# Preparing the second sequence before the first maxima, and the first sequence's query chain first at the cell's end

## What was changed

In the first layer the second sequence's nine steps move from the ramp to the code before it: TensorE does them after the second query product, ScalarE copies around its reads of the first query, VectorE subtracts after the second query's split, GpSimd makes the third part of the keys. SyncE writes all three parts of the first keys before it reads any of them, then writes the second query, reads the second half of the first keys, and writes and reads the second sequence's keys. At the cell's end, the norm of the next layer's first sequence begins one slot earlier; its root, its end, its turn and its split stand at the head of their slots, and the turn and the query product are in one slot. Its six reads are issued by SyncE and ScalarE, three each.

```diff
     def stack_first_k():
-        xs.write_k(sp, 0, k_parts, (0, 1))
-        xs.await_k_written(sp, 0, (0,))
-        xs.read_k(sp, 0, halves[0], xs.half_in, (0,))
-        xs.write_k(sp, 0, k_parts, (2,))
-        for part in (1, 2):
+        xs.write_k(sp, 0, k_parts)
+        for part in WHOLE_K:
             xs.await_k_written(sp, 0, (part,))
             xs.read_k(sp, 0, halves[0], xs.half_in, (part,))
+        xs.write_q(sp, 1)
+        xs.read_k(sp, 0, halves[1], xs.k_in[0])
         xs.spread_ones(sp, 0)
-        xs.read_k(sp, 0, halves[1], xs.k_in[0])
+        xs.write_k(sp, 1, k_parts)
+        sp.wait_ge(xs.prep_out, PREP + 3)
+        xs.load_ctx(sp, A, 2)
+        xs.read_q(sp, 1)
+        xs.await_k_written(sp, 1)
+        xs.read_k(sp, 1, slice(0, PAIRS), xs.k_in[1])
...
     def stacks(b):
-        return b + 2 < PREPARED and (b >= lo or layer == 0)
+        return b + 2 < PREPARED and b >= lo
...
 # tensor, before the turns
     q_product(1)
+    for m in range(PREP):
+        prep(1, m)
...
 # scalar, before the turns
     first.gates(nc, act)
+    for m in range(3):
+        prep(1, m)
     xs.read_q(act, 0)
     act.wait_ge(first.sided, 2)
+    for m in range(3, PREP):
+        prep(1, m)
+        for j in {4: (0,), 5: (1, 2)}.get(m, ()):
+            middle(1, j)
...
 # vector, before the turns
     xs.split_q_place(nc, dve, chains["query"], 1)
+    for j in range(3):
+        k_less_high(1, j)
...
 # the cell's end
-    NEXT_NORM = UNITS * STEPS + 1
-    NEXT_NORMED, NEXT_TURN, NEXT_PRODUCT, NEXT_SPLIT = (NEXT_NORM + k for k in (1, 2, 3, 4))
+    NEXT_NORM = UNITS * STEPS
+    NEXT_TURN, NEXT_SPLIT = NEXT_NORM + 1, NEXT_NORM + 2
...
 # sync
-    xs.stack_q(sp, B)
+    xs.write_q(sp, B)
+    xs.read_q(sp, B, (0, 1, 2))
...
 # scalar, after the slots
+    xs.read_q(act, B, (3, 4, 5))
...
 # vector, at the head of a slot; what stood at its end goes
     for t in SLOTS:
+        if t == NEXT_TURN:
+            xs.norm_end(nc, dve, chains["norm"], B)
+        if t == NEXT_SPLIT:
+            dve.wait_ge(q_mm, 2)
+            xs.split_q(nc, chains["query"], q_bank, B, q_read)
+            dve.wait_ge(q_read, 2)
+            xs.split_q_rest(nc, chains["query"])
+            xs.split_q_place(nc, dve, chains["query"], B)
```

More of the change, by code:

```diff
@@ L370, in await_q_written, with read_q @@
         eng.wait_ge(self.q_written[n % 3], (n // 3 + 1) * 16)
-    def read_q(self, sp, n):
+    def read_q(self, sp, n, listed=tuple(range(len(PRODUCTS)))):
         r = n % 3
@@ L375, in read_q @@
         self.await_q_written(sp, n)
-        for j, (part, _) in enumerate(PRODUCTS):
+        for j in listed:
+            part = PRODUCTS[j][0]
             sp.dma_start(self.q_st[r][PAIR * j:PAIR * j + PAIR, :, :],
@@ L490, in cross_attention @@
         SPACED = (1, 4, 7, 10, 14, 22, 26, 30, 34)
-        RAMP_SPACED = tuple(HALF + 3 + 2 * m for m in range(PREP))
         class Slots:
@@ L523, in prepared_at @@
         def prepared_at(b, s):
-            spaced = SPACED if b >= lo else RAMP_SPACED
-            return spaced.index(s) if prepares(b) and s in spaced else None
+            return SPACED.index(s) if prepares(b) and s in SPACED else None
         def part_at(b, s, j_first=3):
@@ L572, in prepares @@
         def prepares(b):
-            return stacks(b)
+            return lo <= b and b + 2 < PREPARED
         def asks(b):
@@ L604, in turn @@
                         xs.load_ctx(sp, A, b + 3)
-                    if b + 2 < hi:
+                    if b + 2 < hi and (b >= lo or layer == 1):
                         xs.stack_q(sp, b + 2)
@@ L660, in _ @@
                     low(0)
+                    low(1)
                     pool.wait_ge(bo_scaled, 1)
@@ L1346, in _ @@
                 for t in SLOTS:
+                    if t == NEXT_TURN:
+                        xs.root(nc, pool, B)
                     if unit_at(t, SPREAD) is not None:
@@ L1354, in _ @@
                         ln_out.inverse_root(nc).then_inc(out_rstd, 1)
-                    if t == NEXT_NORMED:
-                        xs.root(nc, pool, B)
             @block.tensor
@@ L1433, in _ @@
                 for t in SLOTS:
+                    if t == NEXT_TURN:
+                        pe.wait_ge(exp_done, TOTAL)
+                        xs.turn_tokens(nc, pe, q_bank, B).then_inc(q_mm, 1)
                     if unit_at(t, 0) is not None:
@@ L1444, in _ @@
                     if t == NEXT_TURN:
-                        pe.wait_ge(exp_done, TOTAL)
-                        xs.turn_tokens(nc, pe, q_bank, B).then_inc(q_mm, 1)
-                    if t == NEXT_PRODUCT:
                         pe.wait_ge(q_read, 1)
@@ L1578, in _ @@
                         xs.norm_begin(nc, chains["norm"], B)
-                    if t == NEXT_NORMED:
-                        xs.norm_end(nc, dve, chains["norm"], B)
                     if t == NEXT_TURN:
@@ L1583, in _ @@
                         nc.vector.tensor_copy(xs.xnT[:, :], q_bank[:, 0:S]).then_inc(q_read, 1)
[L1584 to L1589, removed]
 class Group:
```

## The computation

```python
x = x + tanh(g_xattn[0]) * L0_xattn(layernorm(x), ctx_1024, ...)       # 16 heads of 8, 1444 keys
x = x + tanh(g_ffn[0]) * L0_ffn(layernorm(x), ...)                     # six attention nodes: the "cell"
x = x + tanh(g_xattn[1]) * L1_xattn(layernorm(x), ctx_1024, mask, ...) # the same attention, masked
x = x + tanh(g_ffn[1]) * L1_ffn(layernorm(x), ...)                     # a block with experts
# each xattn:
q, k, v = heads(x1 @ wq.T), heads(x2 @ wk.T), heads(x2 @ wv.T)
attn = softmax(q @ k.T * 8 ** -0.5)            # 100 x 1444 for each head
out = (attn @ v) @ wo.T
```

## The kernel as it stood

| what | value |
|---|---|
| time, median of 3 (lowest to highest) | 711.95 us (711.65 to 743.0) |
| the profiled execution: its own time, its span | 713.12 us, 711.4 us |
| TensorE matmuls busy | 612.1 us (86%) |
| VectorE busy | 462.9 us (65%) |
| ScalarE busy | 392.7 us (55%) |
| GpSimd busy | 139.1 us (20%) |
| TensorE's waits for `x_k_st` reads, 34 to 180 us | 29.8 us, in 2 waits |
| VectorE busy in the ramp, 34.5 to 54.6 us | 18.50 of 20.10 us |
| granted clock, 371 to 409 us | 0.50 |

### Its profile

One profiled execution on the slowest core, in us unless ns is written; L12 is line 12 of the kernel. 1 busy time (PEld: TensorE's weight loads), 2 busy tenths in 40 slices (PEclk: granted clock), 3 DMA queues, 4 the chain that ended last, 5 costly groups with the idle time before them and its releaser, 6 DMA issues. The chain is left out here.

```text
span 711.4 us, 14460 instructions; the slowest of 8 cores (701.5 to 711.4 us)
## 1 busy us (share of the span) xinstructions
PE 612.1 (86%) x5125; PEld 372.8 (52%) x5125; DVE 462.9 (65%) x1366; ACT 392.7 (55%) x1005; POOL 139.1 (20%) x197
## 2 busy tenths in 40 slices
PE   5199199999998699999974899999999987996996
PEld 3155055455554366666641355555555545654876
DVE  5398078978785278888886867787777705554122
ACT  3137066767677467777750166665666653863341
POOL 3111000101002067676740011010000005300000
PEclk9689599999999799999985599999999996996999
DMA  5986949189487900000002013915900007000000
GB/s 143 164 115 120 127 95 133 49 140 184 75 149 132 109 1 2 1 2 1 1 2 69 14 55 90 107 22 116 127 3 1 3 1 219 19 2 0 1 1 12
DMA packets 32791, 46.37 MB, mean 65 GB/s; under 512 B 12350, under 2 KB 19654, under 8 KB 32720
## 3 DMA queue, kind: packets, MB, share of 16 engines
q1 hardware_dynamic: 30760, 44.67, 35.5%
q10 hardware_dynamic: 1960, 0.79, 0.7%
HBM read 34.74 MB, written 10.31 MB: 63 GB/s over the span
## 5 line engine op out<-in xcount | busy, mean ns | idle before, releaser
L899 ACT ACTIVATE x_probs<-x_exp_ps 128x400 f32<-128x400 f32 (+1 forms) x384 | 183.9, 505 | 112.5 <-PE x_exp_ps L761 106.1
L733 PE MATMUL x_max_ps<-x_k_st,x_q_st 96*100 96x512 bf16 (+1 forms) x384 | 154.2, 412 | 46.2 <-DMA x_k_st<-x_k_dram 29.8
L965 DVE TENSOR_REDUCE x_max_parts<-x_max_ps 100x1 f32<-100x512 f32 (+1 forms) x192 | 116.0, 653 | 50.1 <-PE x_max_ps L733 47.7
L962 DVE CUSTOM_DVE_ANT_0 x_piece_masked<-x_max_ps,x_mask_q 100x512 bf16<-100x512 f32 (+1 forms) x192 | 118.9, 656 | 39.4 <-PE x_max_ps L733 36.4
L761 PE MATMUL x_exp_ps<-x_q_st,x_k_st 102*128 102x200 bf16 (+1 forms) x768 | 130.3, 252 | 7.4 <-ACT x_probs L899 5.4
L761 PEld LDWEIGHTS x_exp_ps<-x_q_st,x_k_st 102*128 102x128 bf16 (+1 forms) x768 | 70.2, 100 | 65.1 <-ACT x_probs L899 21.4
L733 PEld LDWEIGHTS x_max_ps<-x_k_st,x_q_st 96*100 96x100 bf16 x384 | 49.3, 129 | 97.2 <-issue 25.9
L775 PE MATMUL x_o_ps<-x_probs,x_v 128*18 128x200 f32 x1536 | 84.7, 338 | 1.6 <-ACT x_probs L899 1.6
L757 PE MATMUL x_exp_ps<-x_mask_k,ident_bf 128*128 128x400 bf16 x192 | 65.7, 342 | 3.7 <-ACT x_probs L899 3.7
L646 POOL TENSOR_TENSOR x_k_parts<-x_k_rest,x_k_parts 128x512 bf16<-128x512 f32 (+1 forms) x24 | 26.3, 1100 | 180.1 <-ACT x_k_parts L884 180.1
L1457 ACT ACTIVATE cell_probs<-cell_s_ps,cell_neg_top 100x100 f32<-100x100 f32 x192 | 50.7, 354 | 0.2 <-DVE cell_neg_top L1508 0.2
(11 more groups left out here) (253 smaller groups left out, 941.5 us busy)
## 6 DMA issues: line engine op xcount, KB each, us to landing
x_k_st<-x_k_dram SPq DMA_DIRECT2D x42, 361.0 KB, 12.7
x_k_dram<-x_k_parts SPq DMA_DIRECT2D x24, 361.0 KB, 5.3
x_ctx_raw<-in_ctx SPq DMA_DIRECT2D x8, 704.0 KB
x_k_st<-x_k_dram SPq DMA_DIRECT2D x12, 180.5 KB, 6.5
x_q_st<-x_q_dram SPq DMA_DIRECT2D x42, 50.0 KB, 2.4
moe_w<-in_L_ffn_w SPq DMA_DIRECT2D x1, 2048.0 KB, 10.7
x_q_dram<-x_q_par SPq DMA_DIRECT2D x7, 150.0 KB, 2.2
cell_Wq<-in_L_ffn_Wq SPq DMA_DIRECT2D x1, 384.0 KB
```

The source lines that it names most:

```text
L733: nc.tensor.matmul(max_ps[i % 3][0:S, 0:w], q_st[r][0:SPLIT, h // 2, (h % 2) * S:(h % 2) * S + S], k_st[r][0:SPLIT, h // 2, c0:c0 + w], st ...
L899: nc.scalar.activation(probs[i % (2 * GROUP)][0:k, :], exp_ps[i % 2][0:k, 0:4 * S], ACT.Exp, scale=SCALE).then_inc(xs.exp_out, 1)
L962: nc.vector.tensor_tensor_reduce(piece_masked[:, i % 2, 0:w], piece, mask_q[:, c0:c0 + w], 1.0, LEAST, ALU.add, ALU.max, max_parts[:, h, j ...
L965: nc.vector.tensor_reduce(max_parts[:, h, j:j + 1], piece, AX_X, ALU.max).then_inc(xs.max_out, 1)
```

## A guess before measuring

The prediction took the first layer's attention to be bound by two TensorE waits for stacked keys, not arithmetic or mean DMA rate. Terms 16 + 2 + 1 + 1 = 20 us gave 692 us, range 686 to 699.

## Timing with the edit

New time over old: 0.9879, so faster.

The changed kernel takes 703.08 us (median), beside 711.8 us of the kernel before: a ratio of 0.9879, 95% interval 0.9857 to 0.9902. It is faster by 8.7 us, where 20 were forecast. In some executions a few cores run at a lower granted clock and need longer; the ratios leave out those in which this is large, and in the profiles of the two runs with 1.4 MB less, where two cores had a clock of 0.886 to 0.887, the readings are of the other six.

A forecast was written before the change was run, and what follows sets the result against it.

The forecast's parts named there:

- the start of the first maxima: First-layer ramp: writing the third part of the first keys before the reads are issued may start the maxima 1 us sooner.
- The prediction's own way to the other side: Transfers collide with the first keys' second half, second wait returns, query reads behind ScalarE's copies delay first maxima; time stays 709 us.
- The landing of the second sequence's keys: First layer: keys land about 60, their maxima come near 68, so TensorE's second wait goes, 16 us.
- the first wait: TensorE's 13.80 us wait for stacked keys ahead of the first maxima; TensorE, VectorE and ScalarE idle, so preparation fits there.
- The saving in the ramp: First-layer ramp, paced by VectorE: three subtractions of the second sequence's keys leave it, 0.68 us each, 2 us.
- the second wait: TensorE's 15.99 us wait for stacked keys ahead of the second sequence's maxima; forecast to go, 16 us.
- The cell's end, put at a gain of 1 us: Query chain ready 2 to 3 us sooner, but the other sequences' norms stand behind it on VectorE; counted 1 us.
- their slack of "over 10 us": After the change, the third sequence's keys have over 10 us of slack, as an estimate, so nothing is given back.

## Review

### Why the prediction was wrong

The main cause of the measured outcome: preparing the second sequence early takes away TensorE's wait for its keys (6.3 to 16.0 us, by core), but on four cores the first query now lands at 42.9 to 44.4 us instead of 33.1 to 37.2, so that TensorE begins there 6.3 to 8.5 us later. The transfers run there through full DMA engines (share 0.92 to 1.12 from 20 to 75 us), and the second sequence's keys, in place at 67.3 to 76.0, are a second limit close behind the query. On core 3, the slowest before, the balance up to the second sequence's maxima is: 16.0 us gained with the wait and 2.3 in the ramp, 8.5 lost ahead of the first maxima and 1.1 in the 18 slots between; these begin at 78.0 us instead of 86.7. That is 8.7 us; the core's span falls by 11.3, from 711.4 to 700.1, and no run isolates the 2.6 behind that point. The forecast was 20 us; the direction was right, and the time lies above the range.

- The step that failed and set the time is the start of the first maxima, forecast 1 us sooner because the third key part is written ahead of the reads. On cores 1, 3, 5 and 7 they start 6.3 to 8.5 us later, on the other four within 0.6 us of before. In the new order SyncE issues the second half of the first keys 1.3 us behind the query's reads, on every core, where the kernel before left 1.8 to 7.7 us; on the four late cores these reads then take 15.9 to 18.0 us instead of 9.2 to 11.8. Holding that second half, and all behind it, until the query is in brought the first maxima to 34.8 to 38.5 on all cores; holding only what comes behind it left them at 38.5 to 43.9. Why cores 0, 2, 4 and 6 have the query after 10.2 to 13.7 us at the same 1.3 us stays open. The prediction's own way to the other side had the late query reads in it, but laid them to ScalarE's copies: on core 7 ScalarE ends the three copies at 24.96 and issues the reads at 27.29, once the query's write has landed.
- The landing of the second sequence's keys, put at "about 60", failed too: they land at 67.3 to 76.0, 3 to 5 us before TensorE comes to them. Their writes go out 22.5 to 26.5 us sooner, as forecast, but take 13.3 to 19.1 us instead of 5.2 to 7.3, among the second half of the first keys and the next context. So the reads go out only 8.7 to 20.4 us sooner, and they take 21.2 to 25.0 us, about as before (21.1 to 22.9 for 2.2 MB). The prediction named the engines that stand idle in the first wait; the DMA engines don't. Core 3 before (window, length, busy us of PE, PEld, DVE, ACT and POOL with counts, granted clock, DMA share, GB/s):

```profile
20.00:30.00 10.00, 0.47 (x2) 0.30 (x2) 3.64 (x8) 2.18 (x6) 0.86 (x2) 0.66 0.94 168
30.00:40.00 10.00, 5.44 (x16) 3.15 (x17) 4.51 (x8) 0.59 (x1) 0.00 (x0) 0.50 1.02 140
40.00:50.00 10.00, 9.33 (x42) 5.13 (x41) 9.71 (x18) 4.57 (x8) 2.31 (x2) 0.98 0.89 102
50.00:55.00 5.00, 3.96 (x25) 2.06 (x23) 4.68 (x14) 2.73 (x6) 0.98 (x1) 1.00 0.34 84
55.00:60.00 5.00, 4.93 (x45) 3.06 (x46) 4.26 (x8) 3.88 (x9) 0.00 (x0) 1.00 0.69 164
60.00:65.00 5.00, 4.91 (x43) 2.76 (x41) 4.68 (x13) 3.33 (x8) 1.00 (x2) 1.00 0.47 123
```

The share before the last number is 0.89 to 1.02 from 20 to 50 us, where the transfers were to go, and 0.34 to 0.69 from 50 to 65. After the change it is 0.92 to 1.12 from 20 to 75 us on core 7.
- Either limit alone holds the time. With the first query early and the bytes still there, the wait for the second keys came back: up to 5.7 us with the old order of the first keys (703.19 us), up to 6.6 with all later traffic held until the query was in (706.04). With 1.4 MB less and the query still late, the slowest of the six cores with a granted clock over 0.91 needed 700.2 us. With the old order and 1.4 MB less, the wait was gone on every core, and the six cores with such a clock needed 691.1 to 695.9 us, where 692 was forecast for the time; that kernel leaves out bytes that the result needs.
- The saving in the ramp, 2 us, held: from the first maxima to the first exponentials it is 17.6 to 17.8 us instead of 19.9 to 20.7. With the preparation's products out of the ramp TensorE runs there at the lower of its two clocks: on core 7 the granted clock is 0.50 (1.2 GHz) from 40 to 65 us, where it was 0.72 to 1.00 before. No loss shows from it: from the first exponentials to the second sequence's maxima the 18 slots take 16.8 to 17.3 us on the four late cores, and took 16.1 to 17.4 before without the wait.
- The 16 us of the second wait was the figure of one core. The others waited 6.3 to 13.5 us, and their first maxima came up to 4 us later: the core that the prediction read was the worst in this term.
- The cell's end, put at a gain of 1 us, costs 0.5 to 1.7 us by core: 23.7 to 23.8 us from the last score product to the first masked maximum on VectorE, 22.1 to 23.2 before, and 22.1 to 23.1 with the cell's end put back. The reason was named, that the other sequences' norms stand behind the query on VectorE; what was missed is that they then end the block. With the cell's end put back the time was 702.64 us, not to be told from the changed kernel's.
- That the third sequence's keys cause no wait held, but their slack of "over 10 us" was too high: on core 7 they land at 118.0, and the maxima that need them start at 123.4 on VectorE; on all cores it is 5 to 7 us.

### What to carry to other kernels

Before a transfer is moved forward into idle time of the engines, look at the DMA share of that stretch: here it was 0.89 to 1.02 from 20 to 50 us, and key writes issued some 25 us sooner brought the keys only 5.7 to 19.0 us sooner. A small transfer that releases the first work (here a query of 0.3 MB) should be issued well ahead of the next large one, on all cores: 3.2 to 6.0 us ahead it was in by 33.2 to 35.2 us, 1.3 us ahead by 35.6 to 44.4. Where two waits end within a few us of each other, removing one shows nothing. Read a wait on every core before it is priced: this one was 6.3 to 16.0 us. A chain put first on every in-order engine delays all that stands behind it, so ask whether the stage ends with that chain or with what it pushes back.

### What the runs showed of the hardware

Neighbouring cores fared unlike each other. In the changed kernel cores 1, 3, 5 and 7 got their first query late, with reads issued only 0.8 to 2.4 us later than on their neighbours 0, 2, 4 and 6 (26.4 to 27.3 against 24.9 to 26.3) and first maxima 5 to 9 us later. In the run of the changed order with 1.4 MB less it was cores 1, 2, 5 and 7: again one of each pair of neighbours. It isn't new with the change, as the spans of neighbours were 3.8 to 6.2 us apart in the profile before; nor is it a rule, as in another execution of the changed kernel cores 4 and 5 both needed over 700 us (701.2 and 700.5). The Trainium skill (HBM Reference, Specifications (TRN2)) says that the two cores of a domain share its bandwidth; the pattern of these profiles fits that, but no run here had a core alone, so it isn't shown.

The reads on the second queue were not served first. Core 7 of the changed kernel, 27 to 44 us (queue, kind: packets, MB, share of 16 engines; q10 holds ScalarE's reads of the first query):

```profile
q1 hardware_dynamic: 1041, 2.26, 89.9%
q10 hardware_dynamic: 864, 0.31, 18.5%
```

The Trainium skill (DMA: Bandwidth & Descriptors, Queues, rings and completion order) says that a DMA engine takes turns between the queues that have work, packet by packet. The trace agrees so far as both queues move in this window, the 0.31 MB of q10 spread over nearly 17 us.

Full engines were not a high rate. On that core from 50 to 75 us, mostly the second sequence's stacked reads:

```profile
q1 hardware_dynamic: 1653, 3.20, 100.1%
```

That is 129 GB/s (3.21 MB in 25 us), while the same engines moved 233 GB/s from 40 to 50 us. The Trainium skill (DMA: Bandwidth & Descriptors, Bandwidth) puts a core's share at about 358 GB/s with both cores of a domain streaming. The measurement lies well below that and decides here: for these reads the engines are full at little over a third of it.
